# A two-layer graph network on one core: scores' vector W a made on TensorE, scores laid out as three-piece rows without DRAM, h W in four PSUM banks

### What does this kernel compute?

```python
h = relu(layernorm(x))                                  # x: (2048, 256)
ht = (h @ W).reshape(N, 4, 256).transpose(1, 0, 2)      # W: (256, 1024)
src = einsum('hnd,hd->hn', ht, a[:, :256, 0])
dst = einsum('hnd,hd->hn', ht, a[:, 256:, 0])
e = leaky_relu(src[:, :, None] + dst[:, None, :], 0.01) + adj[None]
x = x + einsum('hij,hjd->hid', softmax(e), ht).mean(axis=0)
h = relu(layernorm(x))
A = (adj != 0)
x = x + A @ (h @ W1 + b1) / A.sum(axis=0)[:, None]
```

### Which lines change?

- **Loads.** SP loads x's first two quarters, W, then x's other two. `a` is no longer broadcast; ACT's queue loads it as 16 rows of 128, PE turns it, ACT copies it to `a_columns`, four times over (destination, destination, destination, source).
- **Norm.** ACT has only the second quarter; DVE does the norm of the first, third and fourth (`x_norm`), and the relu goes into the copy of the turned quarter (`h_columns`). The statistics of the four quarters are spread between the other steps. The small sums over the identity stand ahead of all of them.
- **W a.** PE turns W in 16 blocks, ACT copies it in two parts (`w_columns`), PE multiplies each block by the `a` columns (16 products, 4 columns moving), and DVE scales the result into `wa_spread`, which has for each quarter c of h its 16 columns at 32c and zeros elsewhere.
- **Scores.** Eight fp32 products with 128 stationary columns add up in one bank, so that quarter c comes out at partitions 32c to 32c + 15, three times destination and once source. One ACT copy makes `src_dst_rows` of it; DVE's pieces read it in place. Four transposes give the source columns. Only one copy of the destination scores goes to DRAM, for the broadcast rows of all four heads, that of head 0 last; unit 0's relu reads its row straight from PSUM, where PE spreads it from the pieces.
- **h W.** Groups take turns in four banks (`ps_q`, 4 banks, which also hold the turned h earlier), so group g waits for the lower half of group g - 4. The first group waits for the first quarter's halves and the first half of W's; the other quarters and W's second half are waited for where they are first read. Five groups go to a unit.
- **SP.** The mask's first transpose goes behind the broadcast rows, and these, for heads 2, 3 and 0, behind the second half of W's lower part.

The diff, cut to its core:

```diff
@@ PSUM @@
-        PP = [R[:, 0:2 * BANK], R[:, 2 * BANK:4 * BANK]]
-        PS = [ACC[0], ACC[1], PHB, PGB]
-        PW = [ACC[1], PHB, PGB]
+        Q = psum("ps_q", N)
+        PW = [Q[:, BANK * j:BANK * (j + 1)] for j in range(4)]
+        ACC, PHB, PGB = PW[0:2], PW[2], PW[3]
+        PP = [Q[:, 0:2 * BANK], Q[:, 2 * BANK:4 * BANK]]
...
@@ sync @@
+            load_x(0)
+            load_x(1)
             sp.dma_start(WR[:, :, :], w0.rearrange("(k p) d -> p k d", p=P)).then_inc(w0_in, 16)
-            sp.dma_start(AB[:, :, :].rearrange("p h d -> p (h d)"),
-                         a0.rearrange("h d o -> (h d o)").partition_broadcast(P)).then_inc(a0_in, 16)
+            load_x(2)
+            load_x(3)
...
+            sp.wait_ge(sd_ready, 1)
+            for c in range(4):
+                sp.dma_start(dst_dram[:, BANK * c:BANK * (c + 1)], SD[32 * c:32 * c + HEADS, :])\
+                    .then_inc(dst_stored, 16)
+            sp.wait_ge(dst_stored, 64)
...
+            load_dst(1)
+            sp.wait_ge(w_lo_ready, 2)
+            load_dst(2)
+            load_dst(3)
+            load_dst(0)
             transpose_mask(0)
...
@@ scalar @@
+            a_columns()
             h_relu(1)
+            w_columns(0)
+            w_columns(1)
             h_columns(0)
             h_columns(1)
+            w_high(0)
+            h_high(0)
             h_columns(2)
             h_columns(3)
+            h_high(1)
+            act.wait_ge(sd_summed, 1)
+            nc.scalar.activation(SD[:, :], DSP, ACT.Copy).then_inc(sd_ready, 1)
+            h_high(2)
...
@@ tensor @@
+            keep_warm(12)
+            pe.wait_ge(a0_in, 16)
...
+            turn_h(0)
...
+                            last = nc.tensor.transpose(R[:, c:c + P], WR[:, k, f:f + P], ident[:, :])
...
+            turn_h(1)
...
+                        last = nc.tensor.matmul(WAP[:, k, :, h], WT[:, h, k, d, :], AX[:, :, h, d],
+                                                start=(d == 0), stop=(d == FK - 1))
...
+            keep_warm(6)
+            turn_h(2)
+            pe.wait_ge(wa_ready, 1)
+            scores(0)
+            scores(1)
+            turn_h(3)
+            scores(2)
+            scores(3)
...
             for g in range(GROUPS):
                 weigh(g)
-                if g == 7:
-                    pe.wait_ge(pieces_ready, 1)
-                if 7 <= g <= 19 and g % 4 == 3:
-                    seed((g - 7) // 4, (g - 7) // 4 % 4)
+                if g == 0:
+                    src_columns()
+                if g == 2:
+                    spread_dst0()
+                if g % 5 == 0 and 1 <= g // 5 <= 4:
+                    seed(g // 5 - 1, g // 5 - 1)
...
@@ vector @@
+            x_stats(0)
+            x_stats(1)
+            x_norm(0)
+            x_bias(1)
             vec.wait_ge(w0_in, 16)
...
+            x_stats(2)
...
+            x_stats(3)
+            x_norm(2)
...
+            x_norm(3)
+            w_low(0)
+            h_low(0)
+            h_low(1)
+            pieces()
...
+            hw_low(0)
+            h_low(2)
+            hw_low(1)
+            h_low(3)
+            hw_low(2)
+            w_low(1)
+            hw_low(3)
+            mask_rows(0, 0)
+            hw_low(4)
             logits(0, 0, 0, 0)
-            for g in range(8, 12):
+            for g in range(5, 10):
                 hw_low(g)
             logits(1, 0, 1, 0)
```

336 lines of the change are left out of this document (174 added, 162 removed).

### What did one profiled run look like?

The page is one execution under the profiler, slowest core; times in us unless marked ns, Lnnn a source line. Parts: engine busy times, 40 slices in busy tenths (PEclk is TensorE's granted clock), DMA queues, the critical chain, the costliest instruction groups (busy, mean ns, idle before and its releaser), DMA issues.

```text
span 611.3 us, 9010 instructions
## 1 busy us (share of the span) xinstructions
PE 532.1 (87%) x2991; PEld 304.0 (50%) x2991; DVE 456.6 (75%) x604; ACT 461.6 (76%) x391; POOL 30.9 (5%) x64
## 2 busy tenths in 40 slices
PE   6799669988979898987979898988989799777996
PEld 6333224544536444544545454544545356455885
DVE  5836675887969786979869897888788597363984
ACT  5647775999778977989897997889799696253861
POOL 4000000000000000000000000000000000000211
PEclk9879999999979998999989998999999799888999
DMA  8235151999999999999999999999999999932111
GB/s 321 67 88 200 35 103 32 208 200 217 197 234 196 223 183 220 224 198 235 203 229 200 232 207 218 225 206 230 202 231 205 214 188 202 233 108 83 43 43 43
DMA packets 300319, 108.91 MB, mean 178 GB/s; under 512 B 284748, under 2 KB 295372, under 8 KB 297724
## 3 DMA queue, kind: packets, MB, share of 16 engines
q1 hardware_dynamic: 300296, 108.62, 83.1%
HBM read 30.90 MB, written 6.39 MB: 61 GB/s over the span
## 4 chain that ended last, share of the span: by engine, by line
SPq 34%; PE 24%; ACT 11%; issue 10%; DMA 10%; DVE 8%; DVEq 0%; POOLq 0%; POOL 0%; ACTq 0%
SPq L296 14%; SPq L304 13%; PE ps_relu L804 9%; DMA probs_hi_t<-probs_hi 8%; PE ps_acc L738 7%; ACT logits L529 4%; ACT probs_hi L537 2%; SPq L314 2%; ACT ps_relu L521 2%; DVE probs_lo L943 2%; PE ps_acc L747 2%; DVE logits L934 2%; PE ps_acc L714 1%; PE ps_h L714 1%; DMA hidden_in<-hidden_scratch 1%
## 5 line engine op out<-in xcount | busy, mean ns | idle before, releaser
L738 PE MATMUL ps_acc<-h_w_split,probs_hi_t 128*128 128x512 f16 x1024 | 254.7, 395 | 44.8 <-DMA probs_hi_t<-probs_hi 43.3
L738 PEld LDWEIGHTS ps_acc<-h_w_split,probs_hi_t 128*128 128x128 f16 x1024 | 96.0, 101 | 165.7 <-issue 41.3
L521 ACT ACTIVATE ps_relu<-dst_rows,src_bias 128x2048 f32<-128x2048 f32 x64 | 126.0, 1968 | 63.8 <-DVE small L934 63.6
L934 DVE CUSTOM_DVE_ANT_0 logits<-ps_relu,adj_rows 128x2048 f32<-128x2048 f32 x48 | 109.9, 2290 | 51.8 <-PE ps_relu L724 49.4
L747 PE MATMUL ps_acc<-h_w_split,probs_lo_t 128*128 128x256 f16 x1024 | 122.3, 273 | 0.0
L943 DVE SCALAR_TENSOR_TENSOR probs_lo<-logits,small,probs_hi 128x2048 f16<-128x2048 f32 x48 | 112.7, 2348 | 6.8 <-ACT probs_hi L537 6.8
L747 PEld LDWEIGHTS ps_acc<-h_w_split,probs_lo_t 128*128 128x128 f16 x1024 | 100.1, 98 | 24.1 <-DMA probs_lo_t<-probs_lo 0.4
L537 ACT ACTIVATE probs_hi<-logits,small 128x2048 f16<-128x2048 f32 x48 | 95.5, 1989 | 0.0
L529 ACT ACTIVATE logits<-logits,small 128x2048 f32<-128x2048 f32 x48 | 95.5, 1989 | 0.0
L804 PE MATMUL ps_relu<-hidden_split,mask_columns 128*128 128x512 f32 x256 | 63.0, 407 | 5.1 <-DVE hidden_split L1032 5.1
L804 PEld LDWEIGHTS ps_relu<-hidden_split,mask_columns 128*128 128x128 f32 x256 | 49.6, 195 | 17.0 <-DVE hidden_split L1032 5.8
(11 more groups left out here) (93 smaller groups left out, 380.9 us busy)
## 6 DMA issues: line engine op xcount, KB each, us to landing
adj_rows<-in_adj SPq DMA_DIRECT2D x16, 1024.0 KB, 6.2
dst_rows<-dst_scratch SPq DMA_DIRECT2D x3, 1024.0 KB, 7.0
x_all<-in_x SPq DMA_DIRECT2D x4, 512.0 KB, 5.7
x<-in_x SPq DMA_DIRECT2D x16, 128.0 KB, 2.5
x_scratch<-x SPq DMA_DIRECT2D x16, 128.0 KB, 1.9
hidden_scratch<-hidden SPq DMA_DIRECT2D x16, 128.0 KB, 2.2
out<-out_rows SPq DMA_DIRECT2D x16, 128.0 KB, 1.7
x_in<-x_scratch SPq DMA_DIRECT2D x1, 1792.0 KB, 8.0
```

The costliest lines, as they stand in the source:

```text
L521: nc.scalar.activation(R[:, :], D[:, h, :], ACT.Relu, scale=(1.0 - SLOPE) / SLOPE, bias=src[:, bass.ds(u, 1)]).then_inc(relu_ready, 1)
L738: last = nc.tensor.matmul(ACC[parity][:, :], TA[:, e, b, :], H[:, h, b, :], start=(h == 0 and b == 0), stop=False)
L934: nc.vector.tensor_tensor_reduce(out=logits_of(h, parity), in0=R[:, :], in1=ADJ[:, parity, :], scale=-1.0, scalar=3.0e38, op0=ALU.add, op1 ...
```

### How long did it take before?

| | us |
|---|---|
| runs, median (lowest, highest) | 614.47 (613.7, 615.48) |
| profiled execution, its own time | 613.44 |
| its span in the trace | 611.3 |
| PE busy (share of span) | 532.1 (87%) |
| DVE busy | 456.6 (75%) |
| ACT busy | 461.6 (76%) |
| POOL busy | 30.9 (5%) |

### What did the forecast say?

Prediction: the largest share is SP's DMA transposes in the loop, left unchanged; the stretch ahead shrinks by 8.6 + 3.55 + 3.5 + 2.0 = 17.7 us, profiled 613.44 to 595.7, plus 1.03 for the median: 596.7 us, range 592.5 to 604.

### What happened to the run time?

Faster: a run takes 2.9% less time than it did.

The changed kernel takes 595.85 us, median of four runs (592.88 to 600.35); the kernel before, run four times beside it, takes 614.09 us. The ratio is 0.971 (95% interval 0.964 to 0.978): 18.2 us faster. The forecast was 596.7 us. The profiled execution took 597.32 us, with a span of 595.5 us.

A forecast was written before the change was run, and what follows sets the result against it.

The forecast's parts named there:

- Where the time is: Attention loop, bound by DMA, stays unchanged at 511.9 us; the gain lies wholly in the stretch ahead of it.
- The loop gives it back: Rival: the DMA-bound loop really begins with a transfer of the start, so no gain, 614.5 us; chance 0.04.
- Part 1: Head up to the first group of h W: starts at 29.5 against 38.12 us, -8.6, ends 26.3 and 36.
- the clock term: Head: PE's clock falls after W a's sparse work, the same loss as before charged once, +1.5 us, ends 0 and 6.6.
- TensorE stays slow in the head: Rival: W late, W a, scores and first three groups at 1.2 GHz; gain 10.7, 603.7 us; chance 0.18.
- A page's price for W a: W a's 32 loads at the page's 107 ns make 3.4 us, the sum 0.5 lower; trace has 0.125 a pass.
- Part 2: First group of h W to the first logits: DVE's queue comes last, 12.2 us against 15.75, -3.55.
- Part 3: First to fourth logits: spacing 7.9, 7.9 and 8.2, together 24.0 us against 27.54, -3.5.
- Part 4: Fourth logits to the loop: six groups left instead of eight, 16.0 us against 18.01, -2.0.
- Banks and groupings don't pay: Rival: logits stay 9.81 apart and the rest 18.0; gain 12.15, 602.3 us; chance 0.08.
- Cycling through banks: Rival: bank cycling holds the clock down through all 32 h W groups; +14.2, 628.7 us; chance 0.03.
- The sum: Four stages ahead of the loop save 17.7 us, so the loop starts at 81.7 and the kernel takes 596.7; chance 0.67.

The follow-up runs named there:

- 64 columns (again): Second run of the changed kernel with 64 instead of 4 columns moving in each W a product, both warmings kept: 595.71 us, ratio 0.970.
- h W alone: Kernel before with only the fourth bank and the new placing in h W (five groups to a unit), old head kept: 610.55 us, ratio 0.994.
- the run with 128 columns: Changed kernel with 128 columns moving in W a, second warming removed and eight warming products added ahead of x: 592.97 us, ratio 0.964.

### Why was the prediction right?

- **Where the time is** (right). The loop did what it did before: 510.6 us against 511.9, and 509.6 to 512.9 over all traces. "The loop gives it back" is out: everything won ahead of it reached the end.
- **Part 1, the first group** (sign and mechanism right, size off by 3.0). Chosen 29.5, measured 32.49, and 30.84 to 33.27 in three traces. Step by step: W a began at 15.27 instead of 13.3, because x's first quarter was turned at 10.9 instead of 10.1 and W's transposes took 3.45 instead of 2.1 at the lower clock, with ACT's copies behind them; W a to the spread 5.13 instead of 3.9; spread, six warming products and eight transposes 4.34 instead of 2.8, at the lower clock; scores to the first group 7.75 instead of the 9.5 that I had with the clock's charge. Those are 2.0 + 1.2 + 1.5 - 1.75 = 3.0. **The step that failed is the clock term**, mis-sized and laid on the wrong steps. I took "the same loss once, +1.5" and laid it on the scores, since before they followed an idle PE. The clock did fall, but earlier and for longer, in work that I had priced at full clock, and it was back at 1.00 when the scores began. What it measured: the trace of 64 columns (again), with the same steps (W a 0.06 us longer) and the clock at 1.00 from 10 us on, has its first group at 27.98, beside my 28.0 without the charge, so the clock cost 4.5 us in the changed kernel's first trace, and 2.9 and 5.3 in the two others, where I had charged 1.5. About 0.6 of W a's late start is not the clock: there too x's first quarter was turned from 9.52 on instead of about 9.1, and W a began at 13.90. The rival "TensorE stays slow in the head" was half true: low clock, but no slow group of h W, and 32.5 rather than 35. W landed in time (7.7 us after its issue).
- **A page's price for W a.** The Trainium skill, "TensorE: Matmul & The Clock Gate", section "LDWEIGHTS (loading the stationary operand)", gives a load as its columns divided by 1.2, 107 ns for 128, and the row at full clock has 3.73 / 32 = 0.117 us, between the page's and the 0.122 I took. At the lower clock the changed kernel did eleven passes in 2 us (window 18 to 20), 0.18 us each, well above the page's figure.
- **Part 2** (right: 12.33 against 12.2). The cost of DVE's queue was estimated well: it runs from 37.22, 4.7 behind the first group, to the logits at 44.82, 7.60 against my 7.6. h W alone shows the other chain that had to go too, the pieces behind the lower halves on DVE. That neither part gives it alone was not said.
- **Part 3** (right: 24.04 against 24.0) and **Part 4** (right: 16.01 against 16.0). The circle of relu, exponential, copy and low half is 7.92 long; three banks give 8.24, 8.16 and 8.61. "Banks and groupings don't pay" is out.
- **Cycling through banks** (right to give it little). The rule in the section "A second HAM failure mode: psum-queue depth-cycling" of the same page of the Trainium skill, that short idles between groups make the clock swing, did not bear here: with four banks the granted clock is 1.00 in every window from 26 us to the loop, and the first groups take 1.46 instead of 2.72.
- **The sum.** The head's 3.0 too few are offset in the span by 1.3 that the loop was shorter, which is within its spread. The median came out 0.85 below the forecast because the profiled run was 1.5 above the median here, and 1.03 was added for it being below; that part is luck. What was understood is the order of the steps behind the first group.

### What carries over to other kernels?

Price each step with the clock that its row was taken at, and ask for every stretch of small products whether PE's clock holds, not only for stretches in which PE idles. A low stretch slows whatever step it falls on, and here that was another step from trace to trace of the same kernel. When two halves of a change each remove one of two chains of near equal length, cost them together: alone they gave 0.5 and 1.1 us of a stage, together 3.4. Where a stage has a spread of 2 us, judge an edit by the stages of the trace that it touches and not by the median alone.

### What did the runs show of the hardware that was not expected?

- The granted clock fell from 1.00 to 0.50 while PE was busy for the whole of that 2 us window and at least 1.87 us of the one before, in eight traces of eight with the 4-column W a: in four of them during its fp32 products of 128x128 stationary and 4 moving columns, in four 0.2 to 1.6 us after them. Which of this work it goes by is not shown.
- A pass of such a product takes 0.117 us with 4 columns and 0.120 with 128 (3.84 / 32) at full clock: 32 times the columns cost 3% more time.
- In the first microseconds the clock column doesn't tell how fast PE runs. From 4 to 6 us both traces show 1.00, but the warming products go at 12 instructions in 2 us in the changed kernel and at 16 in the run with 128 columns:

```profile
4.00:6.00 2.00, 2.00 (x12) 2.00 (x11) 1.20 (x4) 0.00 (x0) 0.00 (x0) 1.00 1.09 367
```

```profile
4.00:6.00 2.00, 2.00 (x16) 1.88 (x14) 1.33 (x4) 0.00 (x0) 0.00 (x0) 1.00 1.10 350
```
